# A recommendation tower on one core: layer 2 of the second tile moved behind the last chunk, the bias as two f32r passes, and five comparisons moved from VectorE to ScalarE

### What does this kernel compute?

```python
e = stack([tbl_f[ids[:, f]] for f in range(26)], axis=1)      # 512 x 26 x 128
combined = concat([dense[:, None, :], e], axis=1)             # 512 x 27 x 128
inter = einsum('bfd,bgd->bfg', combined, combined)            # 27 x 27 dots for each sample
z = concat([dense, inter[:, upper triangle], dense], axis=1)  # 128 + 351 + 128 columns
h = relu(z @ W_top1 + b_top1)                                 # 512 x 512
h = relu(h @ W_top2 + b_top2)                                 # 512 x 256
y = h @ W_top3                                                # 512 x 1
```

### What was edited?

1. `ACT_CHUNK`: in the tables with odd index (1, 3, 5, 7, 9, all of 8 chunks) ACT makes the one-hot tiles of chunks 3 and 6, where it made that of chunk 5. DVE makes five fewer.
2. The bias of layer 2 is split once into `b2_hi` and `b2_lo` (f32r), and `one_row` is an f32r row of ones, so `layer2_bias` is two f32r products. The split is three small instructions (two on ACT, one on DVE) behind `w_split(7)`.
3. Layer 2 of tile 1 moves from behind chunk 11 to behind the dense part of tile 3, and writes into a free part of `gram` (`late_layer2`); its layer 3 on DVE moves behind `flip_last_tile`.
4. Groups 14 and 15 are turned earlier: group 14 ahead of layer 1 of tile 2, the first half of 15 ahead of chunk 14, the second behind the turn of h1, both ahead of chunk 15. ACT's list follows.
5. The pairs of tile 3 are turned one block at a time between the steps of layer 2 of tile 2, and the first block of the band is copied by ACT (`first_band_block`), not by DVE.
6. DVE takes `dots_chunk(4)` ahead of `w_split(3)`, and the last dots' first half ahead of `h1_rows_rest(2)`, the second behind it.

```diff
--- before.py
+++ after.py
...
-ACT_CHUNK = [(i, c) for i in range(NOH) for c in ((4,) if CHUNKS[i] > 8 else (5,))]
+ACT_CHUNK = [(i, c) for i in range(NOH) for c in ((3, 6) if i % 2 else (4,) if CHUNKS[i] > 8 else (5,))]
...
-LOOK_ORDER += [("group", 11), ("group", 12), ("layer2", 0), ("layer2", 1), ("group", 13), ("turn", 2)]
-LOOK_ORDER += [("group", 14), ("h1", 2), ("group", 15), ("group", 16), ("layer2", 2), ("turn", 3), ("h1", 3), ("h1", 4)]
+LOOK_ORDER += [("group", 11), ("group", 12), ("layer2", 0), ("group", 13), ("turn", 2)]
+LOOK_ORDER += [("group", 14), ("group", 15), ("h1", 2), ("group", 16), ("turn", 3), ("layer2", 2), ("h1", 3), ("h1", 4)]
...
+        b2_hi = sb("b2_hi", [1, H2], F32R)
+        b2_lo = sb("b2_lo", [1, H2], F32R)
+        one_row = sb("one_row", [1, P], F32R)
...
+        band_act = sem("band_act")
...
-            sp.wait_ge(y_ready, 1)
+            sp.wait_ge(y_ready, 2)
...
+        def late_layer2(t):
+            q = 0 if t == TILES - 1 else CHUNK_Q // 2
+            return gram[:, t // 2, q:q + H2 // P, :].rearrange("b q n -> b (q n)")
...
-            def turn_last_pairs():
+            def turn_last_pairs(k):
...
-                bank = look_bank(("turn", t))
-                pe.wait_ge(dots_act, NCK - 1)
-                pe.wait_ge(dots_dve, NCK - 1)
-                pe.wait_ge(band_ready, 2 * (t + 1))
-                pe.transpose(bank[0:KR, 0:P], band[:, t % 2, 0:KR], ident[:, :]).then_inc(look_full, 1)
-                for k in range(1, KT):
-                    pe.transpose(gram[0:KR, 0, CHUNK_Q // 2 * (k - 1), :], band[:, t % 2, k * KR:(k + 1) * KR],
+                if k == 0:
+                    bank = look_bank(("turn", t))
+                    pe.wait_ge(band_act, 1)
+                    pe.transpose(bank[0:KR, 0:P], band[:, t % 2, 0:KR], ident[:, :]).then_inc(look_full, 1)
+                else:
+                    pe.wait_ge(dots_act, NCK)
+                    pe.wait_ge(dots_dve, NCK)
+                    pe.wait_ge(band_ready, 2 * (t + 1))
+                    pe.transpose(gram[0:KR, k - 1, CHUNK_Q // 2 * (k - 1), :], band[:, t % 2, k * KR:(k + 1) * KR],
...
             def layer2_bank(t):
-                if t < TILES - 1:
+                if t in (0, 2):
...
-                return gram[:, 1, 0:H2 // P, :].rearrange("b q n -> b (q n)")
+                return late_layer2(t)
             def layer2_bias(t):
-                if t < TILES - 1:
+                if t in (0, 2):
...
-                    pe.wait_ge(dots_act, NCK)
-                    pe.wait_ge(dots_dve, NCK)
-                pe.matmul(layer2_bank(t), one_col[0:1, :], b2_sb[0:1, :], start=True, stop=False)
+                    pe.wait_ge(dots_act, NCK if t == 3 else NCK - 1)
+                    pe.wait_ge(dots_dve, NCK if t == 3 else NCK - 1)
+                pe.matmul(layer2_bank(t), one_row[0:1, :], b2_hi[0:1, :], start=True, stop=False)
+                pe.matmul(layer2_bank(t), one_row[0:1, :], b2_lo[0:1, :], start=False, stop=False)
...
             def layer2_first_half(t):
...
-                    pe.wait_ge(w_hi, K1 + N1)
-                    pe.wait_ge(w_lo, K1 + N1)
+                    pe.wait_ge(w_hi, K1 + N1 + 1)
+                    pe.wait_ge(w_lo, K1 + N1 + 1)
...
-                last.then_inc(look_full, 1)
+                last.then_inc(look_full if t == 0 else last_full, 1)
...
-            def layer2_rows_2():
-                wait_look_done(pe, ("h1", 2))
-                for k in range(N1):
+            def layer2_rows_2(ks):
+                if ks[0] == 0:
+                    layer2_bias(2)
+                    wait_look_done(pe, ("h1", 2))
+                for k in ks:
...
-                last.then_inc(look_full, 1)
+                if ks[-1] == N1 - 1:
+                    last.then_inc(look_full, 1)
...
-            layer2_first_half(1)
...
+            turn_group(14)
...
-            turn_group(14)
+            turn_last(0)
+            gram_chunk(14)
...
-            gram_chunk(14)
-            turn_last(0)
+            turn_last(1)
...
-            turn_last(1)
...
-            layer2_bias(2)
-            layer2_rows_2()
+            layer2_first_half(1)
+            layer2_rows_2((0, 1))
+            turn_last_pairs(0)
+            layer2_rows_2((2,))
+            turn_last_pairs(1)
+            turn_last_pairs(2)
+            layer2_rows_2((3,))
...
-            turn_last_pairs()
...
         def last_turned(k):
-            src = gram[0:KR, 0, CHUNK_Q // 2 * (k - 1), :] if k else look[0:KR, LOOK["turn", TILES - 1] % 2, 0:P]
+            src = gram[0:KR, k - 1, CHUNK_Q // 2 * (k - 1), :] if k else look[0:KR, LOOK["turn", TILES - 1] % 2, 0:P]
...
+            def first_band_block():
+                act.wait_ge(flat_act, 1)
+                copy(band[:, (TILES - 1) % 2, 0:KR].rearrange("p (g e) -> p g e", e=BAND),
+                     flat[:, NF - BAND:].rearrange("p (g e) -> p g e", e=NF)[:, 0:KR // BAND, 0:BAND]).then_inc(band_act, 1)
             def flat_half():
...
             def h1_rows_split(n, ks):
...
-                wait_look_full(act, ("layer2", t - 2))
+                if t == 2:
+                    wait_look_full(act, ("layer2", 0))
+                else:
+                    act.wait_ge(last_full, 1)
...
+            copy(one_row[:, :], one_col[0:1, :])
+            copy(b2_hi[:, :], b2_sb[:, :]).then_inc(w_hi, 1)
...
+            group(14)
...
-            group(14)
+            last_group(0)
+            dots_chunk(14)
+            last_group(1)
...
-            dots_chunk(14)
-            last_group(0)
-            last_group(1)
...
+            first_band_block()
...
-            def last_dots():
-                for half in range(2):
-                    a, b = half * CHUNK_Q // 2, (half + 1) * CHUNK_Q // 2
-                    dve.wait_ge(gram_full, NCK + half)
-                    dots_copy(copy, TILES - 1, NCH - 1, 2, a, b)
-                    last = dots_copy(copy, TILES - 1, NCH - 1, 3, a, b)
-                last.then_inc(dots_dve, 1)
+            def last_dots(half):
+                a, b = half * CHUNK_Q // 2, (half + 1) * CHUNK_Q // 2
+                dve.wait_ge(gram_full, NCK + half)
+                dots_copy(copy, TILES - 1, NCH - 1, 2, a, b)
+                last = dots_copy(copy, TILES - 1, NCH - 1, 3, a, b)
+                if half:
+                    last.then_inc(dots_dve, 1)
             def flip_last_tile():
...
-                copy(band[:, t % 2, 0:ONE_AT].rearrange("p (g e) -> p g e", e=BAND),
-                     flat[:, NF - BAND:].rearrange("p (g e) -> p g e", e=NF)[:, :, 0:BAND]).then_inc(band_ready, 1)
+                copy(band[:, t % 2, KR:ONE_AT].rearrange("p (g e) -> p g e", e=BAND),
+                     flat[:, NF - BAND:].rearrange("p (g e) -> p g e", e=NF)[:, KR // BAND:, 0:BAND]).then_inc(band_ready, 1)
...
             def layer3(t):
-                if t < TILES - 1:
+                if t in (0, 2):
...
-                    dve.wait_ge(last_full, 1)
-                    bank = gram[:, 1, 0:H2 // P, :].rearrange("b q n -> b (q n)")
+                    dve.wait_ge(last_full, 1 + t // 2)
+                    bank = late_layer2(t)
...
-                done.then_inc(look_dve if t < TILES - 1 else y_ready, 1)
+                done.then_inc(look_dve if t in (0, 2) else y_ready, 1)
...
+            dots_chunk(4)
...
-            dots_chunk(4)
...
+            dve.wait_ge(w_hi, K1 + N1 + 1)
+            dve.tensor_tensor(b2_lo[:, :], b2_sb[:, :], b2_hi[:, :].bitcast(F32), ALU.subtract).then_inc(w_lo, 1)
...
-            layer3(1)
...
+            dots_chunk(14)
+            last_dots(0)
...
-            dots_chunk(14)
-            last_dots()
+            last_dots(1)
...
+            layer3(1)
+            turn_lo(3)
...
-            turn_lo(3)
...
```

### Where does the old version spend its time?

The page is one execution under the profiler, slowest core; times in us unless marked ns, Lnnn a source line. Parts: engine busy times, 40 slices in busy tenths (PEclk is TensorE's granted clock), DMA queues, the critical chain, the costliest instruction groups (busy, mean ns, idle before and its releaser), DMA issues.

```text
span 115.9 us, 1916 instructions
## 1 busy us (share of the span) xinstructions
PE 104.1 (90%) x670; PEld 90.0 (78%) x670; DVE 81.6 (70%) x188; ACT 67.3 (58%) x118; POOL 73.3 (63%) x73
## 2 busy tenths in 40 slices
PE   4978998699999999799999699999999998689961
PEld 4946686588888888488999599999988987567751
DVE  5489999999999999741769957873576251347431
ACT  4358658999399783956878546563520525341230
POOL 7977787778877787767776777777777720000000
DMA  1899796783974759961221121121121110000000
GB/s 54 249 298 302 251 289 154 280 288 74 322 230 158 254 163 337 361 231 45 54 59 45 45 71 48 45 68 51 45 64 50 45 45 6 0 0 3 0 0 1
DMA packets 7196, 14.74 MB, mean 127 GB/s; under 512 B 1938, under 2 KB 2579, under 8 KB 7187
## 3 DMA queue, kind: packets, MB, share of 16 engines
q1 hardware_dynamic: 4850, 10.36, 26.7%
q0 software_dynamic: 2048, 4.20, 13.6%
q10 hardware_dynamic: 288, 0.07, 0.3%
HBM read 14.62 MB, written 0.00 MB: 126 GB/s over the span
## 4 chain that ended last, share of the span: by engine, by line
PE 45%; DVE 24%; DMA 15%; ACT 9%; issue 3%; SPq 1%; DVEq 0%; ACTq 0%
PE gram L441 20%; DMA table<-in_tbl 15%; DVE onehot L880 12%; DVE table_lo L874 6%; PE late L540 5%; PE late L490 4%; ACT table_hi L685 4%; ACT eT L685 3%; PE look L417 2%; PE late L406 2%; PE look L517 2%; PE look L513 2%; PE late L407 2%; DVE dots L662 1%; PE look L518 1%
## 5 line engine op out<-in xcount | busy, mean ns | idle before, releaser
L365 POOL DMA_INDIRECT e_rows<-in_gathered,idx x64 | 69.7, 1090 | 19.3 <-issue 19.2
L406 PE MATMUL late<-onehot,table_hi 128*128 128x512 f32 x84 | 34.0, 404 | 3.2 <-ACT eT L685 2.2
L407 PE MATMUL late<-onehot,table_lo 128*128 128x512 f32 x84 | 32.9, 392 | 0.0
L441 PE MATMUL gram<-eT 128*123 128x108 f32 x256 | 30.1, 272 | 2.7 <-ACT eT L685 1.8
L880 DVE TENSOR_SCALAR onehot<-ids,row_of_partition 128x512 fp32r<-128x512 int32 x74 | 32.1, 484 | 0.0
L441 PEld LDWEIGHTS gram<-eT 128*123 128x123 f32 x256 | 28.6, 188 | 3.6 <-ACT eT L685 2.5
L406 PEld LDWEIGHTS late<-onehot,table_hi 128*128 128x128 f32 x84 | 15.8, 188 | 8.7 <-ACT eT L685 2.8
L662 DVE COPY dots<-gram 32x216 f32<-32x216 f32 (+3 forms) x34 | 12.6, 371 | 11.4 <-PE gram L441 10.9
L685 ACT ACTIVATE dots<-gram 32x216 f32<-32x216 f32 (+1 forms) x34 | 11.2, 329 | 13.3 <-PE gram L441 13.1
L407 PEld LDWEIGHTS late<-onehot,table_lo 128*128 128x128 f32 x84 | 15.8, 188 | 3.0
L685 ACT ACTIVATE table_hi<-table 128x1024 fp32r<-128x1024 f32 (+2 forms) x11 | 11.2, 1021 | 10.5 <-DMA table<-in_tbl 10.5
(11 more groups left out here) (95 smaller groups left out, 111.1 us busy)
## 6 DMA issues: line engine op xcount, KB each, us to landing
table<-in_tbl SPq DMA_DIRECT2D x7, 512.0 KB, 3.8
ids<-in_ids_bcast SPq DMA_DIRECT2D x10, 256.0 KB, 4.1
w_raw<-in_w SPq DMA_DIRECT2D x7, 256.0 KB
table<-in_tbl SPq DMA_DIRECT2D x2, 640.0 KB, 4.1
e_rows<-in_gathered,idx POOLq DMA_INDIRECT x64, 2.9
table<-in_tbl SPq DMA_DIRECT2D x2, 256.0 KB, 4.1
x_rows<-in_dense SPq DMA_DIRECT2D x1, 256.0 KB, 4.8
w_sb<-in_w SPq DMA_DIRECT2D x1, 128.0 KB
```

What stands on the lines that cost most here:

```text
L365: pool.indirect_dma_start(out=e_rows[:, c % GROUPS_AHEAD, k, :], out_offset=None, in_=gathered[:, :], in_offset=bass.IndirectOffsetOnAxis( ...
L406: pe.matmul(bank, table_hi[0:KP, i % 2, c, :], hot, start=c == 0, stop=False)
L407: last = pe.matmul(bank, table_lo[0:KP, i % 2, c, :], hot, start=False, stop=c == CHUNKS[i] - 1)
L441: last = pe.matmul(gram[0:ROWS_OUT, n % 2, q, 0:QUADS * NG_COL], eT_flat[:, b * SLOTS:b * SLOTS + ROWS_OUT], eT[:, b:b + QUADS, 0:NG_COL], ...
```

### What were the times without the change?

| what | us |
|---|---|
| median of 3 runs | 120.72 |
| the three runs | 118.15, 120.72, 260.74 |
| the profiled execution, whole | 117.65 |
| its span, first to last instruction | 115.9 |
| PE busy in the span | 104.1 |
| DVE busy | 81.6 |
| POOL busy | 73.3 |
| ACT busy | 67.3 |

### Did it help?

The edit saved 4.6% of the run time.

| what | before | after |
|---|---|---|
| profiled execution, whole | 117.65 | 112.72 |
| its span | 115.9 | 111.0 |
| median of its runs | 119.5 (4 runs) | 112.78 (4 runs, 112.31 to 112.94) |

The ratio of after to before is 0.954, 95% interval 0.949 to 0.958: faster, 4.6%. It compares undisturbed runs alone, which leaves out two of the four runs of before, 120.72 and 260.74 us. I had forecast 114.5 us with a range of 112.6 to 117.4, so the time lies inside, near its lower end. In the profiled executions the gain is 4.9 us where the sum said 3.6.

The account below looks back on a forecast made before the run. No engine was taken to bind the whole span: DVE and ACT nearly full in the one-hot stage, PE waiting in the tail. From 117.65 us, +0.7 - 0.6 - 1.9 - 1.8 gave 114.0; forecast 114.5, range 112.6 to 117.4.

Parts of the forecast that it names:

- Part 1: One-hot stage: moving five comparisons from DVE to ACT ends the stage 0.7 us later; bounds 1.3 gain to 6.8 loss.
- Part 2: Chunk 6: DVE doing chunk 4's dots ahead of a split saves 0.6 us of PE's wait; bounds 0 to 0.9.
- Part 3: Layer 2's bias: two f32r passes of 0.24 us replace the f32 product, saving 1.9 us over the tiles.
- My low bound of 0.8: Bias saving if one f32r pass takes half of today's 0.62 us and only the 0.32 behind it shrinks.
- Part 4: Tail from 96 us: four PE waits go, 2.1 us, less 0.3 for type changes: 1.8 saved; bounds 0.8 to 2.4.
- The slack: Tail: ACT's band block ends 0.9 us before the first turn, DVE's chain 1.2 before PE asks for the second block.
- Gathers: POOL's gathers set a floor at group 14: only 0.8 us of further early gain could come through; sum unchanged.
- 1 (gathers bind): One-hot stage gains 1.3 us, then PE waits at group 14 for its last gather: 112.6 to 113.2 us, chance 0.14.
- 2 and 4 (ACT binds): One-hot stage: ACT's delay adds up, 115.3 to 116.3 us, chance 0.13; all five comparisons on the path, 120.1, chance 0.03.
- 3 and 5: Tail: waits only change place, 115.8 us, chance 0.07; pairs wait for the band, it does nothing, 117.2, chance 0.03.
- The level: Lowest run's distance of 0.5 us above the profiled execution kept, so 114.0 became the forecast of 114.5 us.

Follow-up runs that it names:

- only_cmp: The kernel before with only the five one-hot comparisons moved to ACT: 117.69 us, ratio to before 0.997.
- undo_cmp: The changed kernel with ACT's comparisons as before, one per table: 114.12 us, ratio to before 0.971, span 1.1 us above the changed kernel's.
- undo_bias: The changed kernel with the f32 bias product of before: 113.56 us, ratio to before 0.968.
- wide kernels: The changed kernel with the bias product padded to 128 rows, as one product (111.34 us) or as two (111.13 us).
- undo_move: The changed kernel with layer 2 of tile 1 and its layer 3 back behind chunk 11: 113.84 us, ratio to before 0.968.
- cmp_157: The changed kernel with ACT's second comparison in tables 1, 5 and 7 only: 112.96 us, ratio to before 0.955.
- cmp_all2: The changed kernel with two comparisons on ACT in every table: 116.55 us, ratio to before 0.996.
- wide_1579: wide_bias with ACT's second comparison in tables 1, 5, 7 and 9, not in 3: 110.97 us, ratio to before 0.948.
- wide_bias: The changed kernel with the bias as one f32r product over 128 rows in place of two one-row products: 111.34 us, ratio to before 0.946.

### Why was the prediction right, and where it was not?

- **Part 1, five comparisons, +0.7.** The steps came as described (split of table 4 at 22.98, DVE's wait 1.22, PE's new waits of 0.27 and 0.21), each a little smaller. The gain at the other end was larger, in part by luck: the loads of tables 3 and 9 took 3.39 and 4.20 us where they had taken 3.79 and 4.46, and ACT's splits of these tables started 0.71 and 0.61 us earlier (17.05 and 45.25 against 17.76 and 45.86). PE's first wait, 0.87 here, is 1.60 in only_cmp. The start of the gram stage moved by -0.16 (changed against before), +0.31 (changed against undo_cmp) and +0.48 (only_cmp against before), and over the kernels with this set it lies at 52.2 to 53.6. So the term is between -0.2 and +0.5, and 0.7 was too large by 0.2 to 0.9. What the part is really worth, 1.1 us by undo_cmp, lies in a place to which I had given a paragraph, and which I had put at nothing in the sum.
- **Part 2, -0.6.** Measured 0.60 by the distance of the chunks. Right.
- **Part 3, the bias, -1.9.** Mis-sized: 0.6 by the span of undo_bias, 0.8 by the medians. The step that failed is "Two f32r passes take 0.24, and no change of type stands behind them". The price of 0.12 came from products of 128 rows, and there was no row of an f32r product of one row. What the runs showed in its place: the bias and its successor take 0.74 us in the chain and not 0.36, because going to one row and back costs two slow starts each. My low bound of 0.8 was about the truth, for a reason I had not seen. The wide kernels show that a further 1.2 to 1.5 us were to be had by the shape.
- **Part 4, -1.8.** Mis-sized the other way. I counted the idle time in front of a product and took something off. The groups gave 2.6 and the pairs 0.5 when undone singly, 3.1 together, which is what is left of the 3.89 us behind chunk 11 without the bias's 0.8. The move by itself takes no wait of before away; it covers a wait of 0.84 that would have come up otherwise, and is worth 1.2. All four waits went, and each had cost a restart on top of its idle time (0.2, and 0.25 for each half of chunk 15). I had written that "the distance on the path is rather 2.4" and then used 2.1. The 0.2 to 0.3 that I took off for the band's turns between f32r products was not there: they take 0.11 and 0.22 us in the chain (101.37 and 101.84), the products behind them 0.12.
- Parts 3 and 4 together: predicted 3.7, measured 3.89 from chunk 11 to layer 1 of tile 3. The sum was right by luck: two errors, of 1.1 and 1.3 us, cancelled. The start of layer 1, predicted 19.4 us behind chunk 11, came at 19.3 and would have confirmed both wrong terms; only the single undos tell them apart.
- **The slack.** Predicted 0.9 us for ACT's block and 1.2 for the rest of the band. undo_move, which takes 1.9 us of PE's cover away, brought a wait of 0.84 for the first: the slack was about 1.1. PE took 4.1 us for the products ahead of it (97.27 to 101.37), not 3.4, since the slow starts of two biases lie there.
- **Gathers.** The floor was the right thing to look for, and its place was for the most part wrong: I watched group 14, but in undo_cmp and cmp_157 it binds at groups 10 and 11 first, and costs only some 0.2 more at 14. In the changed kernel nothing waits for a gather. The rule on the shared port (the Trainium skill's page "SBUF — State Buffer", section "SBUF: two separate sides", which the prediction cites) pointed the right way; by undo_cmp it decided over a microsecond, where I said that the sum does not change. The runs show the gathers' times and DVE's work, not the port, so that the port is the cause is not shown.
- **Rivals.** 1 (gathers bind): not in the changed kernel, seen in undo_cmp and cmp_157. 2 and 4 (ACT binds): not in the changed kernel, seen in cmp_all2, which gave back 3.8 us of the gain. 3 and 5: no waits of this kind in the profile.
- **The level.** 114.5 held 0.5 us for the distance between the profiled run and the runs; after the change there was none (112.72 and 112.78).

Open: why the last gather moves by up to 2 us between kernels with the same comparisons, why five comparisons move it by three times their share, why the wide kernels start the gram stage earlier, and whether wide_1579 is better than wide_bias.

### What carries over to other kernels?

A wait of PE costs its idle time and a restart, so turning an operand one block ahead of its use is worth more than the profile's idle column says. An engine that never waits and is never waited for is a floor for everything else: write down for each of its products when it is ready and when it is used, since a gain upstream ends there, as cmp_157 did, and a change that seems to be worth nothing, as only_cmp was, can be what lets the others through. Take the price of a small product from a row of its own shape, and count the products behind it as well; a bias padded to 128 rows was cheaper than one of a single row.

### What did the runs show of the hardware?

- Between f32r products of 256 columns, which start 0.12 us apart, a change from 128 rows to one costs two slow starts (0.20 and 0.22), and the change back two more (0.21 and 0.22; starts from 97.72 to 98.57 in the changed kernel). A change from 128 rows to 126 shows no such step: at 512 columns the starts stay 0.23 apart (90.26, 90.49, 90.72, 90.95, the last two of 126 rows).
- PE behind a wait, in the chain: 8 gram instructions take 1.11 us against 0.86 in a run (half of the 1.71 for 16), four turns 0.63 against 0.44.
- Gathers issued by POOL take 0.94 us each, but for a few, once DVE's comparisons are over and 0.94 to 1.9 beside them, and the last came some 0.4 us earlier for each of five comparisons moved from DVE to ACT, 0.3 for each of the next five.
